# A routing table with 32-byte entries, filled later from other buffers, in a fused attention and expert kernel

## The chip, the cores and the metric

The kernel runs on one core of a Trainium2 chip. The core has five instruction streams: TensorE (PE, with its weight loads as PEld), VectorE (DVE), ScalarE (ACT), GpSimd (POOL) and SyncE (SP, which here only issues transfers), and 16 DMA engines that all of them share. The metric is the time of the program on the device in microseconds, as the median of several runs.

## The reference, cut to what matters

Four sequences of 512 tokens with 256 features. A gated cross attention with 16 heads comes first, then a gated layer of 8 experts, where each token goes to the one expert with the highest gate probability.

```python
x = x + tanh(g_xattn[0]) * attention(layernorm(x), ctx, ctx, adj, mask, Wq, bq, Wk, bk, Wv, bv, Wo, bo)

def ffn(h):                                   # h = layernorm(x), 2048 tokens of 256 features
    p = softmax(h @ gate_w.T)                 # 8 experts
    e, w = argmax(p), max(p)
    out = 0
    for k in range(8):
        y = relu(h @ w1[k] + b1[k]) @ w2[k] + b2[k]
        out += where(e == k, y * w, 0)
    return out

x = x + tanh(g_ffn[0]) * ffn(layernorm(x))
```

## The kernel before

**The attention loop.** Four passes, one for each sequence (B = 4), of 64 steps each (TILES = 64). A step handles one tile of 128 queries by 512 keys of one head: TensorE makes the scores (L931), VectorE adds the mask and takes the row extreme (L1577), GpSimd (three steps in four, L681) or ScalarE (the fourth, L1246) shifts them, TensorE transposes the tile four steps later (L942), ScalarE takes the exponential (L1220), and TensorE weighs the values (L954). There are six score buffers. The order of everything that is woven between the steps is written out by hand as step numbers. The first ten steps (LAG = 10) run ahead of the passes. Queries and keys reach their stacked layout by 64 KB transfers that SP and ScalarE issue (L352); the scores of step 8, 16 and 24 of the first pass each wait for the next group of these (`s_first`).

**The tail of a pass.** Attention rows are projected, added to x and normalised in `rows` (L1405 to L1436), a buffer of 2 by 512 floats in each partition that is first written at step 31 or so of the first pass. SP stores them to `x1_d` and `xn_d` in HBM. Then VectorE routes 512 tokens: the expert of each, its weight, and its place in a table.

**The slot table.** `slot_d` in HBM has 8 regions of 2048 entries, one region for each expert. An entry is a token number and that token's weight, 8 bytes in all. GpSimd fills the table before the loop with "no token" (L596 to L601) out of a buffer `empty` of its own, and waits for the fill at L714. In each pass it then writes 128 entries at a time by an indirect transfer, a scatter: `pair` holds the entries and `posi` their places (`to_slots`, L643). The first pass carries places outside the table and writes nothing; passes two to four write the first 1536 tokens; the last 512 are written after the loop in four more scatters, two and two. Tokens of one expert get neighbouring entries.

**The expert phase.** The 2048 tokens make 23 tiles of at most 128 tokens of one expert. Five of them (EARLY = 5) are known before the last 512 tokens are routed. SP waits for all scatters of the loop, then loads their entries (L493 to L496), 128 entries of 8 bytes to 128 partitions, and GpSimd gathers the rows by those numbers (`early_normed`, `early_x`). Before these loads SP waits for VectorE's `base_i` (L1545) at L489 and issues three weight loads of 1 MB (`early_w1`). The other 18 tiles (LATE = 18) follow the same way after the last scatter: SP waits for `base_i` (L1755) and for the scatters, and loads the entries (L518); GpSimd copies the numbers to `lidx` (L744) and gathers the normalised rows (L746) and the x rows (L752); TensorE turns them (L1095), multiplies by w1 (L1118) and w2 (L1128); GpSimd scatters 128 finished rows of 1 KB to the output (L673, L758). TensorE's program puts the first turn of a late tile between the two halves of the second product of the fifth early tile (`early_y`, L1054), which the wait at L1093 orders:

```python
sp.wait_ge(r_eid, 1)
sp.wait_ge(r_scat, (B + 1) * (16 * QT))
for v in range(2):
    load_slots(v, v)
```

Of the kernel before, what the change touches and what calls it, by code (L numbers as in the profile page):

```python
# [10 lines left out]
I32 = mybir.dt.int32  # L11
ds = bass.ds

P = 128
# [11 lines left out]
def build(nc, x, ctx_in, mask, g_xattn, g_ffn, adj, Wq, bq, Wk, bk, Wv, bv, Wo, bo,  # L26
          gate_w, w1, b1, w2, b2, out):
    B, S, E = x.shape
    X, _, DFF = w1.shape
    D = P // PAIRS  # L30
    H = E // D
    QT = S // P
    EC = E // P
    FC = DFF // P
    TOK = B * S
# [9 lines left out]
    EOUT = 4  # L45
    assert LATE % 2 == 0
    HG = 4
    NG = H // HG
    QH = 2
    GROUPS = QH * NG  # L50
    QPG = QT // QH
    TPG = QPG * HG
    TILES = GROUPS * TPG
    HALF = S // QH
    VW = 32
    HALF_ORDER = (0, 2, 1, 3)
    NQ = P // (HG * D)
    assert (D, H, E, S, NQ) == (16, 16, 256, 512, 2)
# [105 lines left out]
    with ExitStack() as st:  # L164
        def sb(name, shape, dt=F32):
            return st.enter_context(nc.sbuf_tensor(name, shape, dt))

        def sem(name):
            return st.enter_context(nc.semaphore(name))
# [45 lines left out]
        rows = sb("rows", [P, 2, 2 * E])  # L215
# [22 lines left out]
        mv2 = sb("mv2", [P, 2, 2])  # L238
        rstd2 = sb("rstd2", [P, 2])
        ids = sb("ids", [P, B + 1, QT], I32)  # L240
        pair = sb("pair", [P, QT, 2], I32)
        posi = sb("posi", [P, QT], I32)
        empty = sb("empty", [P, TOK * X // P, 2], I32)
        slots = sb("slots", [P, SLOTS_R, 2], I32)
        eid = sb("eid", [P, SLOTS_R], I32)
        base_i = sb("base_i", [P, SLOTS_R], I32)
# [25 lines left out]

        x1_d = nc.dram_tensor("x1_d", [TOK + 1, E], F32, kind="Internal").ap()
        xn_d = nc.dram_tensor("xn_d", [TOK + 1, E], F32, kind="Internal").ap()
        slot_d = nc.dram_tensor("slot_d", [X * TOK + P, 2], I32, kind="Internal").ap()

        x_v = x.rearrange("b (t p) e -> b p t e", p=P)
        c_v = ctx_in.rearrange("b (t p) e -> b p t e", p=P)
# [15 lines left out]
        t_x, t_out = ([sem(f"{n}{k}") for k in range(2)] for n in ("t_xres", "t_out"))  # L294
        s_adj, s_perm, s_issued = sem("adj"), sem("perm"), sem("issued")
        s_first = [sem(f"first{g}") for g in range(NG)]
        r_fill = sem("r_fill")
        s_eps, t_eps, s_half = sem("eps"), sem("t_eps"), sem("half")
        s_md = [sem("md0"), sem("md1")]
        (t_rinv, t_attn, t_atT, t_x1, t_stat, t_mv, t_rstd, t_row, t_x2T, t_rowfree, r_dve, t_ones) = [  # L300
# [6 lines left out]
        r_slots = [sem("r_slots0"), sem("r_slots1")]  # L307
        (f_xt, f_xgT, f_h, f_hT, f_y, f_tmp, f_out, f_gi) = [
            sem("f_" + n) for n in ("xt", "xgT", "h", "hT", "y", "tmp", "out", "gi")]
        e_dve, e_eid, e_slots, e_idx = (sem("e_" + n) for n in ("dve", "eid", "slots", "idx"))  # L310
# [60 lines left out]
        def _(sp):  # L371
# [121 lines left out]
            sp.wait_ge(r_scat, B * (16 * QT))  # L493
            for s in range(EARLY):
                at = sp.value_load(base_i[0:1, s:s + 1], min_val=0, max_val=X * TOK)
                sp.dma_start(slots[:, s], slot_d[ds(at, P), :]).then_inc(e_slots, 16)  # L496
            sp.wait_ge(s_score, last * TILES + 6 * TILES // 8)
            for e in range(X // 2, X, 2):
                load_w2(e)
# [12 lines left out]
            def load_slots(j, v, after=None):  # L512


                at = sp.value_load(base_i[0:1, ds(j + EARLY, 1)], min_val=0, max_val=X * TOK)
                if after is not None:
                    sp.wait_ge(f_xt, after + EARLY)
                sp.dma_start(slots[:, ds(j + EARLY, 1), :].rearrange("p s a -> p (s a)"),  # L518
                             slot_d[ds(at, P), :]).then_inc(r_slots[v], 16)

            def load_w1(j, v, after=None):

# [23 lines left out]
        def _(po):  # L546
# [46 lines left out]
            po.memset(o_sb[:, :, 1, :], 1.0).then_inc(t_ones, 1)  # L593
            po.memset(logit[:], 0.0).then_inc(t_ones, 1)

            po.memset(empty[:, :, 0], TOK).then_inc(r_init, 1)  # L596
            po.memset(empty[:, :, 1], 0).then_inc(r_init, 1)
            po.memset(zrow, 0.0).then_inc(r_init, 1)
            po.wait_ge(r_init, 3)
            po.dma_start(slot_d[0:X * TOK].rearrange("(p s) a -> p s a", p=P), empty[:]).then_inc(r_fill, 16)  # L600
            po.dma_start(slot_d[X * TOK:], empty[:, 0]).then_inc(r_fill, 16)  # L601
            for d in (x1_d, xn_d):
                po.dma_start(d[TOK:TOK + 1, :], zrow).then_inc(r_fill, 16)

# [29 lines left out]
            def pairs(b, call):  # L634

                if call <= B:
                    po.tensor_copy(pair[:, :, 0], ids[:, ds(b, 1), :].rearrange("p b t -> p (b t)")).then_inc(r_ids, 1)
                po.wait_ge(r_ids, b + 1)
                po.wait_ge(r_wt, call + 1)
                wait_apart(po, r_pair, call + 1)  # L640
# [36 lines left out]
            def step(b, n, last=False):  # L677
                if (n < TILES or not last) and not shift_on_act(n, last):
                    m = n % TILES % NB
                    wait_apart(po, s_masked, b * TILES + n + 1)  # L680
                    po.tensor_scalar(prob[:, m], prob[:, m], -1.0, negmax[:, m:m + 1], ALU.mult, ALU.add  # L681
                                     ).then_inc(s_shpool, 1)
                if n in OUT_RSTD[last]:
                    tail_rstd(b, OUT_RSTD[last][n])
                if n == SLOT_STEPS[last][0]:
                    pairs(b, b)
                if n in SLOT_STEPS[last]:
                    to_slots(SLOT_STEPS[last].index(n))
                if n == SCATTERED_STEP[last]:
                    slots_written(b)  # L690
                if n in LATE_MASK_STEPS:
                    if b > 0 and LATE_MASK_STEPS[n] == QT // 2:
                        wait_apart(po, s_masked, b * TILES)
                    mask(b, LATE_MASK_STEPS[n])
                if last:
                    if n == INDEX_STEP:
                        early_index()
                    if n in NORMED_STEPS:
                        early_normed(NORMED_STEPS.index(n))
                    return  # L700
                if n == RSTD_STEP and b + 2 < B:
                    norm(b + 2)
                if n in CAST_STEPS:
                    i, what, m = CAST_STEPS[n]
                    cast(b, i, int(what == "next k"), m)
                if n in SPLIT_STEPS:
                    i, what, m = SPLIT_STEPS[n]
                    split(int(what == "next k"), m, b + 1)
                if n in MASK_STEPS:
                    if MASK_STEPS[n] == 0:  # L710
                        wait_apart(po, s_masked, b * TILES + TILES // 2)
                    mask(b + 1, MASK_STEPS[n])

            po.wait_ge(r_fill, 64)  # L714
            for n in range(LAG):
                step(0, n)
            for b in range(B - 1):
                for n in range(LAG, LAG + TILES):
                    step(b, n)
# [629 lines left out]
        def _(ve):  # L1349
# [35 lines left out]
            def tail_use(b, i, what, k):  # L1385
                o = sp_bank[i % 2]
                if what == "heads":
                    u = k % 2
                    o4 = o[:].rearrange("p (h w) -> p h w", w=VW)
                    ve.wait_ge(s_m, ready(b, i))  # L1390
                    ve.reciprocal(rinv[:, u], o4[:, :, D]).then_inc(t_rinv, 1)
                    ve.wait_ge(t_rinv, b * 4 + k + 1)
                    ve.tensor_tensor(attn[:, u].rearrange("p (h d) -> p h d", d=D), o4[:, :, 0:D],
                                     rinv[:, u].rearrange("p (h o) -> p h o", o=1).to_broadcast([P, H, D]),
                                     ALU.mult).then_inc(t_attn, 1)
                    ve.wait_ge(t_attn, b * 4 + k + 1)
                    ve.sem_inc(s_md[i % 2], 1)
                if what == "out":
                    u = k % 2
                    r = rows[:, u]  # L1400
                    ve.wait_ge(s_m, ready(b, i))
                    ve.wait_ge(t_x[u], b * 32 + (8 * (k - u) + 16))

                    ve.wait_ge(t_rowfree, b * 4 + k + 1)
                    ve.tensor_tensor(r[:, 0:E], o[:, 0:E], bob[:], ALU.add).then_inc(s_md[i % 2], 1)  # L1405
                    ve.wait_ge(s_md[i % 2], free(b, i) + 1)
                    ve.scalar_tensor_tensor(out=r[:, 0:E], in0=r[:, 0:E], scalar=tg[:, 0:1], in1=xres[:, u],
                                            op0=ALU.mult, op1=ALU.add).then_inc(t_x1, 1)
                if what == "gate":
                    ve.wait_ge(s_m, ready(b, i))  # L1410
                    t = (k[0] + 2) % 4
                    ve.tensor_copy(logit[:, t:t + len(k), :].rearrange("p t x -> p (t x)"),
                                   o[:, 0:len(k) * X]).then_inc(s_md[i % 2], 1)
                if what == "rank":
                    ve.wait_ge(s_m, ready(b, i))
                    if b < B:
                        place_tokens(b, i, o, b)
                    else:
                        if k == 1:
                            first = LAST_TAIL.index(("rank", 0)) + LAST_SHIFT  # L1420
                            ve.wait_ge(s_md[first % 2], free(B, first) + 1)
                        place_tokens(b, i, o, b + k, *RANKED[k])
                        place_rest(b, b + k, *RANKED[k])
# [23 lines left out]
            class Links:  # L1447

                k = 0
# [52 lines left out]
            class Early:  # L1502

                k = 0
# [164 lines left out]
            ve.wait_ge(s_vinit, 2)  # L1669
            ve.wait_ge(s_const, 19)  # L1670
            ve.wait_ge(t_ones, 2)
            ve.wait_ge(r_fill, 64)
            ve.sem_inc(t_rowfree, 2)
            ve.sem_inc(r_free, 1)
            ve.sem_inc(s_osb, 2)
# [127 lines left out]
```

## Time and profile before

| | |
|---|---|
| median of 3 runs | 562.48 us (561.35 to 563.74) |
| the profiled execution | 560.88 us, of which the span from the first to the last instruction is 558.9 us |
| busy share of the span | PE 95%, PEld 73%, ACT 55%, DVE 54%, POOL 53% |
| TensorE's mean granted clock | 0.992 of full speed |
| DMA | 77.23 MB, mean 138 GB/s |

Times in the trace are microseconds from the start of the span. A row of the timeline has start, duration, engine, line, operation, output and input, and the number of instructions merged into it; in square brackets stands the idle time of the engine before it and what ended that. A row of the chain of waits has start, duration and the work that the end of the program hung on at that time.

### The profile page before, as it was taken

Reading aid. Unit: us, or ns where it says so; the run is one execution under the profiler, and the core shown is the slowest. Engines: PE = TensorE matmul, PEld = TensorE weight load, DVE = VectorE, ACT = ScalarE, POOL = GpSimd, SP = SyncE. Lnnn points to the kernel's source line nnn. Section 1 sums busy time; section 2 is a strip of 40 time slices with the busy share of each in tenths; the row PEclk is TensorE's granted clock in tenths of the full one; section 3 lists DMA queues with packets and bytes.
Section 4 is the critical chain, followed back from the end, with each engine's and each line's share of the span. In section 5 each row is a group of like instructions: output and inputs, shape, how many; then the busy total and the mean of one; then the engine's idle time right before and its main releaser. Section 6 shows DMA issues by size and latency. Waiting matters only on the chain.

```text
span 558.9 us, 13305 instructions
## 1 busy us (share of the span) xinstructions
PE 530.5 (95%) x4123; PEld 407.6 (73%) x4124; DVE 302.2 (54%) x923; ACT 308.8 (55%) x678; POOL 296.8 (53%) x423
## 2 busy tenths in 40 slices
PE   8999999999999998999999999889988999999997
PEld 5577667667666666666677666558977999999996
DVE  2676577976677975667885878844420211111111
ACT  4366678675678654778675676563232333333332
POOL 5444567665566673468484556556124444444451
PEclk9999999999999998999999999999998999999999
DMA  8633525401315510204530066599326556555560
GB/s 291 189 114 104 186 65 187 146 21 38 114 39 187 153 41 1 77 9 153 180 77 2 18 201 216 168 305 310 87 79 219 195 159 214 182 192 198 203 203 2
DMA packets 51392, 77.23 MB, mean 138 GB/s; under 512 B 9944, under 2 KB 34600, under 8 KB 51208
## 3 DMA queue, kind: packets, MB, share of 16 engines
q1 hardware_dynamic: 46600, 67.72, 37.5%
q0 software_dynamic: 4096, 8.29, 5.1%
q8 instruction: 29, 0.48, 0.5%
q10 hardware_dynamic: 640, 0.52, 0.3%
q14 instruction: 27, 0.22, 0.2%
HBM read 52.76 MB, written 7.89 MB: 109 GB/s over the span
## 4 chain that ended last, share of the span: by engine, by line
PE 50%; DMA 5%; DVE 3%; issue 2%; SPq 1%; ACT 1%; POOL 1%; DVEq 0%; POOLq 0%; ACTq 0%
PE bank L1118 12%; PE bank L1128 11%; PE bank L942 8%; PE bank L954 5%; PE bank L931 4%; DMA slot_d<-pair,posi 3%; PE bank L1032 2%; PE bank L1054 2%; DVE prob L1577 2%; PE bank L869 1%; PE bank L834 1%; PE bank L915 1%; DMA slots<-slot_d 1%; DMA rows<-xn_d,lidx 1%; PE bank L1095 1%
## 5 line engine op out<-in xcount | busy, mean ns | idle before, releaser
L1577 DVE CUSTOM_DVE_ANT_0 prob<-bank,adjm 128x512 f32<-128x512 f32 x256 | 172.6, 688 | 75.3 <-issue 43.7
L1220 ACT ACTIVATE pt<-bank 128x512 f32<-128x512 f32 x256 | 152.0, 596 | 93.7 <-PE bank L942 87.8
L681 POOL TENSOR_SCALAR prob<-prob,negmax 128x512 f32<-128x512 f32 x190 | 132.5, 700 | 125.5 <-DVE negmax L1577 119.1
L942 PE MATMUL bank<-ident,prob 128*128 128x128 f32 x1024 | 155.0, 274 | 3.8 <-ACT pt L1220 2.5
L942 PEld LDWEIGHTS bank<-ident,prob 128*128 128x128 f32 x1024 | 124.7, 141 | 40.8 <-issue 12.8
L1290 ACT ACTIVATE adjm<-bank,colsm 128x128 f32<-128x128 f32 x184 | 52.6, 368 | 104.5 <-PE bank L1118 85.1
L931 PE MATMUL bank<-w2s 128*128 128x512 bf16 x256 | 97.5, 381 | 9.5 <-DVE negmax L1577 7.3
L954 PE MATMUL bank<-pt,vals 128*32 128x256 f32 x1024 | 68.3, 385 | 1.5 <-issue 0.7
L1118 PEld LDWEIGHTS bank<-xT,pt 128*128 128x128 f32 x576 | 67.2, 192 | 0.9
L1118 PE MATMUL bank<-xT,pt 128*128 128x128 f32 x576 | 67.2, 275 | 0.0
L1128 PE MATMUL bank<-w2s,adjm 128*128 x288 | 65.1, 379 | 0.0
L1128 PEld LDWEIGHTS bank<-w2s,adjm 128*128 128x128 f32 x288 | 53.3, 190 | 6.5
L1246 ACT ACTIVATE prob<-prob,negmax 128x512 f32<-128x512 f32 x66 | 47.4, 719 | 12.8 <-DVE negmax L1577 11.4
L931 PEld LDWEIGHTS bank<-w2s 128*128 128x128 bf16 x256 | 25.5, 100 | 32.8 <-DVE negmax L1577 15.8
L1772 DVE SCALAR_TENSOR_TENSOR cT<-bank,slots,rows 128x256 f32<-128x256 f32 x18 | 8.7, 484 | 66.0 <-PE bank L1128 66.0
L954 PEld LDWEIGHTS bank<-pt,vals 128*32 128x32 f32 x1024 | 27.0, 109 | 23.4 <-issue 10.7
L1765 DVE SCALAR_TENSOR_TENSOR rows<-maski,slots,rows 128x256 f32<-128x256 f32 x18 | 8.7, 484 | 46.3 <-DMA rows<-x_d,lidx 34.6
L643 POOL DMA_INDIRECT slot_d<-pair,posi x20 | 21.0, 1048 | 18.7 <-DVE posi L1500 12.3
L744 POOL COPY lidx<-slots 128x1 int32<-128x1 int32 x18 | 4.6, 255 | 49.4 <-DMA slots<-slot_d 49.3
L758 POOL DMA_INDIRECT out_y<-cT,lidx x18 | 18.3, 1015 | 15.9 <-DVE cT L1772 11.1
L746 POOL DMA_INDIRECT rows<-xn_d,lidx x18 | 18.2, 1009 | 14.3 <-POOL lidx L744 14.3
L608 POOL TENSOR_TENSOR adjm<-adjr,maski 128x512 f32<-128x512 f32 x16 | 20.6, 1289 | 2.2 <-ACT maski L1209 2.2
(194 smaller groups left out, 628.2 us busy)
## 6 DMA issues: line engine op xcount, KB each, us to landing
pt<-in_L_ffn_w SPq DMA_DIRECT2D x19, 1024.0 KB, 4.9
w2s<-parts SPq DMA_DIRECT2D x96, 128.0 KB
w2s<-in_L_ffn_w SPq DMA_DIRECT2D x8, 1024.0 KB, 9.8
maski<-in_mask_Bx1xSxS_ik SPq DMA_DIRECT2D x4, 1024.0 KB, 5.7
w2s<-parts SPq DMA_DIRECT2D x56, 64.0 KB, 2.1
xres<-in_x SPq DMA_DIRECT2D x18, 128.0 KB, 2.5
x_d<-rows SPq DMA_DIRECT2D x18, 128.0 KB
xn_d<-rows SPq DMA_DIRECT2D x18, 128.0 KB
```

Source lines behind the costliest of these rows:

```text
L608: po.tensor_tensor(adjm[:, qt], adjr[:, qt], maski[:, qt].bitcast(F32), ALU.subtract).then_inc(s_adjm, 1)
L643: po.indirect_dma_start(slot_d, bass.IndirectOffsetOnAxis(ap=posi[:, t:t + 1], axis=0), pair[:, t], None, bounds_check=X * TOK - 1, oob_is ...
L681: po.tensor_scalar(prob[:, m], prob[:, m], -1.0, negmax[:, m:m + 1], ALU.mult, ALU.add).then_inc(s_shpool, 1)
L931: pe.matmul(sc_bank[m][:], q, k, start=True, stop=True).then_inc(s_score, 1)
L942: mm = pe.transpose(tr_bank[n % NTB][:, c * P:(c + 1) * P], prob[:, n % TILES % NB, c * P:(c + 1) * P], ident[:])
L954: mm = pe.matmul(pv_bank[32 * j:32 * j + 32, (g % 2) * HALF:(g % 2 + 1) * HALF], vals[:, c, hg * HG + j, :], pt[:, g % 2, c, j, :], start= ...
L1118: mm = pe.matmul(h_bank(u, c), w1s[:, v, k, c * P:(c + 1) * P], xgT[:, u, k], start=k == 0, stop=k == EC - 1)
L1128: mm = pe.matmul(y_bank(u), hT[:, u, c], w2s[:, ds(e, 1), c, :].rearrange("p x e -> p (x e)"), start=c == 0, stop=c == FC - 1)
L1220: act.activation(pt[:, g % 2, :, j, q2 * P:(q2 + 1) * P], tr_bank[c % NTB][:].rearrange("p (c q) -> p c q", c=QT), ACT.Exp).then_inc(s_cac ...
L1246: act.activation(prob[:, m], prob[:, m], ACT.Identity, scale=-1.0, bias=negmax[:, m:m + 1]).then_inc(s_shact, 1)
L1290: act.activation(hT[:, u, c], h_bank(u, c), ACT.Relu, bias=b1c[:, ds(e * FC + c, 1)]).then_inc(f_hT, 1)
L1577: ve.tensor_tensor_reduce(out=prob[:, m % NB], in0=sc_bank[m % NS][:], in1=adjm[:, qt], scale=-1.0, scalar=BIG, op0=ALU.add, op1=ALU.min, ...
```

## The change

An entry of `slot_d` grows from 2 to 8 integers, of which two are used as before; `pair` grows with it, and its other six columns are set to zero once. Loads of entries take the first two integers of each, so they read with a stride of 32 bytes where they read a contiguous block. The fill is 512 KB in place of 128 KB. It comes from the `rows` buffers, seen as 128 entries of 8 integers in each partition, in place of a buffer of its own. It is set and issued by GpSimd behind the first ten steps of the attention loop, in place of ahead of the loop. It has a semaphore of its own, `r_filled`: VectorE waits for it before it first writes `rows`, and GpSimd before the first scatter. The wait for the two other small stores ahead of the loop counts 32 in place of 64.

```diff
+    ENTRY = 8
...
-        pair = sb("pair", [P, QT, 2], I32)
+        pair = sb("pair", [P, QT, ENTRY], I32)
...
-        empty = sb("empty", [P, TOK * X // P, 2], I32)
+        empty = rows[:].rearrange("p u e -> p (u e)").rearrange("p (s a) -> p s a", a=ENTRY).bitcast(I32)
...
-        slot_d = nc.dram_tensor("slot_d", [X * TOK + P, 2], I32, kind="Internal").ap()
+        slot_d = nc.dram_tensor("slot_d", [X * TOK + P, ENTRY], I32, kind="Internal").ap()
...
-                sp.dma_start(slots[:, s], slot_d[ds(at, P), :]).then_inc(e_slots, 16)
+                sp.dma_start(slots[:, s], slot_d[ds(at, P), 0:2]).then_inc(e_slots, 16)
...
-                             slot_d[ds(at, P), :]).then_inc(r_slots[v], 16)
+                             slot_d[ds(at, P), 0:2]).then_inc(r_slots[v], 16)
...
-            po.memset(empty[:, :, 0], TOK).then_inc(r_init, 1)
-            po.memset(empty[:, :, 1], 0).then_inc(r_init, 1)
             po.memset(zrow, 0.0).then_inc(r_init, 1)
-            po.wait_ge(r_init, 3)
-            po.dma_start(slot_d[0:X * TOK].rearrange("(p s) a -> p s a", p=P), empty[:]).then_inc(r_fill, 16)
-            po.dma_start(slot_d[X * TOK:], empty[:, 0]).then_inc(r_fill, 16)
+            po.wait_ge(r_init, 1)
...
                 if n == SLOT_STEPS[last][0]:
+                    if b == 0:
+                        po.wait_ge(r_filled, 32)
                     pairs(b, b)
...
-            po.wait_ge(r_fill, 64)
+            po.wait_ge(r_fill, 32)
             for n in range(LAG):
                 step(0, n)
+            po.memset(empty[:, :, 0:1], TOK).then_inc(r_init, 1)
+            po.memset(empty[:, :, 1:], 0).then_inc(r_init, 1)
+            po.memset(pair[:, :, 2:], 0).then_inc(r_init, 1)
+            po.wait_ge(r_init, 4)
+            po.dma_start(slot_d[0:X * TOK].rearrange("(p s) a -> p s a", p=P), empty[:]).then_inc(r_filled, 16)
+            po.dma_start(slot_d[X * TOK:], empty[:, 0]).then_inc(r_filled, 16)
...
+                    if b == 0 and k == 0:
+                        ve.wait_ge(r_filled, 32)
                     ve.wait_ge(t_rowfree, b * 4 + k + 1)
                     ve.tensor_tensor(r[:, 0:E], o[:, 0:E], bob[:], ALU.add).then_inc(s_md[i % 2], 1)
...
-            ve.wait_ge(r_fill, 64)
+            ve.wait_ge(r_fill, 32)
```

## Rows read from the trace of the kernel before

**Rows 1.** The page's chain of waits, shares of the span by line.

```profile
PE bank L1118 12%; PE bank L1128 11%; PE bank L942 8%; PE bank L954 5%; PE bank L931 4%; DMA slot_d<-pair,posi 3%; PE bank L1032 2%; PE bank L1054 2%; DVE prob L1577 2%; PE bank L869 1%; PE bank L834 1%; PE bank L915 1%; DMA slots<-slot_d 1%; DMA rows<-xn_d,lidx 1%; PE bank L1095 1%
```

**Rows 2.** Chain of waits, end of the last pass.

```profile
349.09 7.82 DMA slot_d<-pair,posi
...
362.14 5.32 DMA slots<-slot_d
...
370.57 1.09 PE bank L942 x8
```

**Rows 3.** Timeline of SP, end of the last pass.

```profile
354.16 0.39 SPq L486 DMA_DIRECT2D adjr<-in_L_ffn_w  x1
...
356.48 0.38 SPq L486 DMA_DIRECT2D xcin<-in_L_ffn_w  x1
357.64 4.84 SPq L496 DMA_DIRECT2D slots<-slot_d  x5
```

**Rows 4.** Chain of waits, from the last scatter into the loop over late tiles.

```profile
403.78 7.91 DMA slot_d<-pair,posi
...
412.52 1.74 DMA slots<-slot_d
...
415.44 5.09 DMA rows<-xn_d,lidx
...
420.57 0.69 PE bank L1095 x2
...
421.33 3.29 PE bank L1054 x8
...
428.41 3.46 PE bank L1128 x16
```

**Rows 5.** Timeline of TensorE, the first turn of a late tile.

```profile
420.57 0.69 PE L1095 MATMUL bank<-ident,rows 128*128 128x128 f32 x2 [3.80 <-DMA rows<-xn_d,lidx]
```

**Rows 6.** Windows: length, then busy us of PE, PEld, DVE, ACT, POOL, PEclk, DMA.

```profile
419.00:420.00 1.00, 0.00 (x0) 0.00 (x0) 0.00 (x0) 0.00 (x0) 0.71 (x1) 1.00 1.00 373
...
422.00:423.00 1.00, 1.00 (x4) 0.82 (x3) 0.00 (x0) 0.00 (x0) 0.28 (x1) 0.50 1.10 119
```

**Rows 7.** Timeline of VectorE: the two writes of base_i.

```profile
352.51 0.58 DVE L1545 TENSOR_SCALAR base_i<-bf 128x5 int32<-128x5 f32 x1
...
407.23 0.24 DVE L1755 TENSOR_SCALAR base_i<-bf,least 128x19 int32<-128x19 f32 x1
```

**Rows 8.** DMA view of 405 to 406.5, packets and issues; L758's landing.

```profile
DMA packets 32, 0.00 MB, mean 1 GB/s; under 512 B 32, under 2 KB 32, under 8 KB 32
...
out_y<-cT,eidx POOLq DMA_INDIRECT x1, 7.2
...
DMA to landing us min/median/max: 2.1/3.5/6.5
```

**Rows 9.** Loads of entries between 345 and 370: issue to landing.

```profile
DMA to landing us min/median/max: 5.3/7.0/8.8
```

**Rows 10.** Timeline of GpSimd: the fill ahead of the loop, and step 9 to 12.

```profile
12.77 0.21 POOL L596 MEMSET empty<- 128x128 int32 x1
...
13.68 0.83 POOL L600 DMA_DIRECT2D slot_d<-empty  x1 [0.31 <-POOL atT L598]
14.51 0.56 POOL L601 DMA_DIRECT2D slot_d<-empty  x1
...
39.47 1.49 POOL L681 TENSOR_SCALAR prob<-prob,negmax 128x512 f32<-128x512 f32 x2 [0.28 <-DVE negmax L1577]
44.89 0.69 POOL L681 TENSOR_SCALAR prob<-prob,negmax 128x512 f32<-128x512 f32 x1 [3.93 <-DVE negmax L1577]
```

**Rows 11.** Timeline of TensorE (transposes of step 10, scores of step 16) and SP.

```profile
46.63 0.60 PE L942 MATMUL bank<-ident,prob 128*128 128x128 f32 x4
...
49.75 0.38 PE L931 MATMUL bank<-w2s 128*128 128x512 bf16 x1
...
18.51 38.48 SPq L352 DMA_DIRECT2D w2s<-parts  x56
```

More of the change, by code:

```diff
@@ L296, in build @@
         s_first = [sem(f"first{g}") for g in range(NG)]
-        r_fill = sem("r_fill")
+        r_fill, r_filled = sem("r_fill"), sem("r_filled")
         s_eps, t_eps, s_half = sem("eps"), sem("t_eps"), sem("half")
```

## The prediction

> **What bounds the kernel now.** I read the busy shares first: TensorE works for 95% of the span and nothing else reaches 60% (the table above). So a change that touches no matmul can gain only where TensorE stands still, and the chain of waits shows where the program's end hangs on something else. Grouped by line it is TensorE nearly throughout, but it has one entry that the change is about: the scatter into the slot table, 3% of the span [rows 1]. In order of time that entry is two pieces, 7.82 us at the end of the last pass and 7.91 us before the late tiles [rows 2, 4]. A share in the chain is not yet a gain: the next wait behind each piece has to be looked up.
>
> **The first piece is worth nothing.** SP waits there for the scatter, which lands at 349.09 + 7.82 = 356.91. But before that SP issues three weight loads, the last at 356.48, and each takes it (356.48 - 354.16)/2 = 1.16 us. The first load of entries was issued at 357.64, just 1.16 us after the last weight load [rows 3]. SP didn't wait; the scatter came in as SP arrived. If it lands earlier, SP still comes from `base_i` and three loads, and what follows (the entry loads, 5.32 us, then the index copy, the gathers and TensorE at 370.57 [rows 2]) keeps its time. Gain 0.
>
> **The second piece has TensorE behind it.** The last scatter is issued at 403.78 and lands 7.91 us later, at 411.69. SP then issues the load of entries at 412.52, 0.8 us later; it lands after 1.74 us, the gather of rows is issued at 415.44 and lands after 5.09 us, and TensorE turns those rows at 420.57 [rows 4]. TensorE stood still before it for 3.80 us, from 416.77 [rows 5]. During that stillness the granted clock still reads 1.00 (2.4 GHz), and after it 0.50 (1.2 GHz) [rows 6]: so the eight matmuls of L1054 behind it took 3.29 us, where sixteen of the same shape in the loop take 3.46 us, 1.73 for eight [rows 4].
>
> **What else SP waits for there.** `base_i` is ready at 407.23 + 0.24 = 407.47 [rows 7]. At the first place SP's next transfer came 354.16 - 353.09 = 1.07 us after `base_i` [rows 3, 7]. So with the scatter gone from the path the entry load goes out at about 408.54 in place of 412.52: 3.98 us earlier at most. The gather then lands at 416.55, and TensorE is free at 416.77. All 3.80 us of stillness go, if the scatter lands by about 408, which is 4.1 us after its issue.
>
> **What the scatter will cost with 32 bytes.** This is the disputed term; no scatter of 32 bytes is in the trace. Near rows: the scatters of 8 bytes take 7.82 and 7.91 us [rows 2, 4], though the packets of the last one fall between 405 and 406.5, within 2.7 us of its issue [rows 8]. The five microseconds after that pass behind the engines' packets. The output scatter issued behind it, at 405.09, moves 128 rows of 1 KB, 128 times the bytes, but lands after 7.2 us, at 412.3, only 0.6 us after the slots: it seems held up by them. Later output scatters land after 3.5 us in the median (2.1 to 6.5), beside 1 MB weight loads that ours does not have beside it [rows 8]. So the size of the transfer is not what costs: the smallness of the single write is, or that several of them fall into one stretch of memory (128 bytes hold 16 entries of one expert). With 32 bytes both causes are weaker by four. The bounds are 3.5 us and 7.9 us; a price below 3.5 brings no more, since `base_i` limits, and one over 7.9 has no row for it (both shapes are 128 single writes from 128 partitions). I take about 3.5, the row of a scatter whose single writes are large, because the extra time follows the smallness of the write and not the bytes.
>
> The Trainium skill speaks on both sides of this. "DMA: Bandwidth & Descriptors", Specifications, says that below 512 bytes the engine reads, modifies and writes back; by that a write of 32 bytes costs what one of 8 does and the change gains nothing (the second rival below). "Collectives: The Full Stack", Rules for kernel authors, says that 32-byte alignment prevents such a read-modify-write; by that the full gain stands. The trace agrees with both that 8 bytes are slow, and shows nothing between 8 bytes and 1 KB.
>
> **The sum at this place.** The stillness: 3.80 us. The clock: from the turn to the end of L1054 it is 421.33 + 3.29 - 420.57 = 4.05 us now. At full clock the eight matmuls take 1.73, and ahead of them stands the turn with the register load behind it, 421.33 - 420.57 = 0.76 if that load hides under nothing, 0.35 (half of 0.69) if it does: 2.49 or 2.08. I take 2.49, so 1.56 us. Together 5.36 us. Behind it come the first late weights, issued by SP 2.6 us behind the entries and moving with them, and the gathers of the third tile; both move 3.98 us, TensorE 5.36. TensorE doesn't wait at any later turn in the chain [rows 1], so some slack is there; without any the gain would be 3.98. I take 5.3 us.
>
> **The fill, moved.** Ahead of the loop GpSimd loses two memsets and two issues (0.21 x 2 + 0.83 + 0.56 = 1.8 us [rows 10]); but the first scores wait for the stack loads that SP begins at 18.51 [rows 11], so I count 0. Behind step 9 it gets: a memset of 128 elements (0.21), one of 896 (7 x 0.21 = 1.5 at most), a small one (0.2), the gap of 0.31 and the issues 0.83 + 0.56: 3.6 us [rows 10]. Queued behind them is the shift of step 10, the second of the pair that ended at 40.96; it would end at 44.6, and TensorE wants it at 46.63 [rows 11]. The next shift waits for VectorE until 44.89 anyway, after 3.93 us of idleness [rows 10]. So cover is there and it costs 0; without the cover it would be 3.6 us. The 512 KB of the fill take 512 KB / 373 GB/s = 1.4 us of all DMA engines [rows 6]. They fall on SP's stack loads, 56 in 38.48 us or 0.69 us each: the fortieth goes out at about 45.3 and its group is needed at 49.75 [rows 11]. Two to three microseconds of slack remain: 0. The two waits for `r_filled` stand at step 31 and step 54 of the first pass, 20 and 40 steps behind the issue: 0. The strided entry loads have the same 128 pieces of 8 bytes: 0, with the rival below.
>
> **How this stands to the runs.** The profiled execution took 560.88 us, so it would become 555.6. The median of the three runs is 562.48, 1.6 us more; it becomes 557.2. The runs lie within 2.4 us of each other; 0.5% is 2.8 us, about what a measurement of this kernel can tell from no change.
>
> **The rivals.**
> - *The 32-byte write is cheaper, but not enough.* If what costs is neighbours in one stretch of memory, a quarter of them still meet. With a landing between 4.5 and 7 us, the entry load moves 0.9 to 3.4 us; with the middle, 5.9, the gain is 2.0 us of stillness and the clock's 1.56 (the stillness left, 1.8 us, is well below the one after which the clock fell): 3.5 us, 559.0. For it: two causes can't be told apart here. Against: nothing in the rows.
> - *The change doesn't do what it says.* A 32-byte write still costs what an 8-byte write does. Then the scatter lands at 411.7 as before and all else is hidden: 562.5. For it: the rows have no scatter below 1 KB that is fast.
> - *The strided entry loads become slower.* The place is the end of the last pass: the last of five loads lands after 5.32 us among weight loads at full DMA rate, GpSimd waits for it with the shifts behind it, and TensorE waits for those [rows 2, 9]. Each extra microsecond there is one on the end. Against it: the pieces stay 128 of 8 bytes. With a scatter that gains nothing it decides from 2.8 us on, half of 5.32 more: 565.3. With the full gain of 5.3 it would need 8.1.
>
> **How the numbers follow.** Full gain 0.57, part of it 0.18, no effect 0.17, slower 0.08. The predicted time is the first: 557.2, by itself 555.5 to 558.8. The range reaches over the second case and to the edge of the third, 555.2 to 561.6; left out are most of "no effect" and the slow case. Faster by over 0.5%: the first and three quarters of the second, 0.70; within: 0.22; slower: 0.08.
>
> **What would show it.** In the profile after, the last scatter should leave the chain: SP waits for `base_i`, the entry load goes out near 408.5 on this clock, the turn at L1095 has no idle time before it, the clock reads 1.00 through, and L1054's second half takes 1.7 us. The scatter at the end of the last pass may stay or go without effect. GpSimd's idle time behind step 10 should hold the fill, with no wait of TensorE at the transposes of step 10 or the scores of step 16 and 24. The prediction is wrong if that scatter still lands after more than 7 us, if the turn still waits as long for another reason, or if entry loads near 362 take longer than 5.3 us.

## The result and the profile after

The changed kernel takes 553.54 us (median of 4 runs, 552.32 to 555.0), the kernel before beside it 561.91 (4 runs, 560.54 to 563.74): ratio 0.9854, 95% interval 0.983 to 0.9878, so 8.4 us less. The direction was forecast, the size was not: 557.2 was predicted, and the result lies 1.7 us under the range's lower end. The profiled executions differ by less: 560.88 against 554.23, spans 558.9 and 552.3. Both the 6.6 us between those spans and the 1.8 us beyond them need an explanation.

The page's chain of waits after, by line. The entry that the change is about, 3% of the span in [rows 1], is gone:

```profile
PE bank L1123 12%; PE bank L1133 11%; PE bank L947 8%; PE bank L959 5%; PE bank L936 4%; DVE prob L1584 2%; PE bank L1037 2%; PE bank L1059 2%; PE bank L839 1%; PE bank L920 1%; PE bank L874 1%; DMA rows<-xn_d,lidx 1%; PE bank L909 1%; PE bank L901 1%; PE bank L1100 1%
```

The place before the late tiles, where the gain was expected, in four views of the kernel after. First the chain of waits, which answers to [rows 4]:

```profile
405.92 1.78 DMA slots<-slot_d
408.10 0.78 issue
408.87 6.31 DMA rows<-xn_d,lidx
416.00 1.99 PE bank L1059 x8
417.99 3.57 PE bank L1123 x32
```

The timeline of VectorE and that of TensorE [rows 5, 7]:

```profile
404.90 0.23 DVE L1762 TENSOR_SCALAR base_i<-bf,least 128x19 int32<-128x19 f32 x1
```

```profile
415.23 0.44 PE L1100 MATMUL bank<-ident,rows 128*128 128x128 f32 x2 [0.80 <-DMA rows<-xn_d,lidx]
```

And the windows (length, busy us of PE, PEld, DVE, ACT, POOL, granted clock, DMA share, GB/s), to set beside [rows 6]:

```profile
416.00:420.00 4.00, 4.00 (x28) 3.79 (x29) 0.91 (x2) 0.25 (x2) 0.98 (x1) 1.00 0.82 223
```

The entry load goes out 0.79 us after `base_i` and no longer waits for a scatter. TensorE stands still for 0.80 us in place of 3.80, its clock stays at 2.4 GHz, and the eight matmuls behind the turn take 1.99 us in place of 3.29. This is the place as predicted, worth 3.00 + 1.30 = 4.3 us. The table below has 3.7 us for the whole end: the other 0.6 us are lost between the last exponential, which comes 2.9 us earlier, and `base_i`, which comes 2.3 us earlier.

The fill in its new place, timeline of GpSimd [rows 10]. The shift of step 10 ends at 44.50:

```profile
40.10 0.33 POOL L716 MEMSET rows<- 128x128 int32 x1
40.27 0.90 POOL L717 MEMSET rows<- 128x896 int32 x1
...
42.56 0.67 POOL L720 DMA_DIRECT2D slot_d<-rows  x1 [1.33 <-issue]
43.22 0.56 POOL L721 DMA_DIRECT2D slot_d<-rows  x1
43.80 0.70 POOL L678 TENSOR_SCALAR prob<-prob,negmax 128x512 f32<-128x512 f32 x1
```

To find what the place before the late tiles doesn't explain, I set the 256 exponentials of ScalarE (L1220 before, L1225 after) beside each other, one for each step of the loop. Worked out from their starts in the two traces:

```
                                          before    after   difference
first exponential                          33.16    33.17     +0.01
steps 16 to 24                             11.55    12.27     +0.72
steps 56 to 64                              9.66    10.01     +0.35
steps 128 to 136 (third pass begins)       15.63    12.03     -3.60
steps 232 to 255                           32.60    32.30     -0.30
last exponential to the end of the span   186.20   182.54     -3.66
```

All other steps agree within 0.1 us. So a second place, from 204 to 219 us on the clock of before, gave 3.6 us, and nothing in the prediction speaks of it. The timelines of ScalarE there, before:

```profile
207.00 0.60 ACT L1220 ACTIVATE pt<-bank 128x512 f32<-128x512 f32 x1 [0.83 <-issue]
210.55 0.60 ACT L1220 ACTIVATE pt<-bank 128x512 f32<-128x512 f32 x1 [2.96 <-PE bank L942]
```

and after, where the two run back to back:

```profile
208.05 1.25 ACT L1225 ACTIVATE pt<-bank 128x512 f32<-128x512 f32 x2 [0.83 <-PE bank L947]
```

Before, ScalarE stops for 2.96 us. The timeline of TensorE has a wait for it:

```profile
211.30 0.63 PE L942 MATMUL bank<-ident,prob 128*128 128x128 f32 x4 [1.60 <-ACT pt L1220]
```

and then the clock falls (windows of before, columns as above):

```profile
208.00:212.00 4.00, 2.40 (x23) 1.20 (x15) 3.28 (x10) 1.45 (x3) 2.32 (x4) 1.00 0.00 0
212.00:216.00 4.00, 3.75 (x12) 3.13 (x12) 1.47 (x5) 1.61 (x4) 1.89 (x3) 0.57 0.00 0
```

What ScalarE waited for stands in its row: TensorE's transposes (`PE bank L942`). The chain of waits of before has the moment:

```profile
208.94 1.59 PE bank L942 x4
210.53 0.02 issue
210.55 0.03 ACT pt L1220
```

A signal here is an increment of a semaphore, and the trace records when one arrives. The transpose that ScalarE needed ends at 207.61, and TensorE's signal arrives at 210.53. (Ends of matmuls are modelled in the profile, so the matmul itself may have been late and not only its signal, but TensorE's next matmuls start in their usual order.) Five signals of TensorE that were due from 207.61 to 209.70 arrive together, from 210.53 to 210.84. VectorE, which waits for two of TensorE's signals, goes on at 210.78. SyncE waits for a store of `rows` to `xn_d`, and that signal too arrives late, at 210.48. SyncE's waits, before and then after, where the store no longer is what it waits for:

```profile
SPq L428 <- DMA xn_d<-rows: 9.6, 1, 9.6
```

```profile
SPq L429 <- ACT x2T L1197: 2.2, 1, 2.2
```

From the store's issue to its last signal that the trace has, before takes 10.1 us and after 1.8. Between 206.54 and 210.46 the trace of before records no signal of any engine. Some records are missing there, for VectorE and GpSimd went on releasing each other meanwhile; but the three engines that waited go on just when the late signals arrive. So ScalarE stopped because signals of TensorE arrived late, at a time when those of a store did as well.

A fetch of code is slow there too. The DMA view of 202 to 204 us has packets, MB, and the time they took as a share of 16 engines, that is of 32 us. Before, and then after:

```profile
q8 instruction: 1, 0.02, 11.8%
```

```profile
q8 instruction: 1, 0.02, 3.0%
```

It is one packet of 16 KB on a queue whose kind the profile gives as "instruction": it fetches engines' code. Before it takes 3.77 us (203.40 to 207.17), after 0.96. It starts between the third scatter of that pass (199.2) and the fourth (205.4). In the whole trace of before 11 such packets are slow (over 1.9 us on q8, over 0.9 on q14), 10 of them next to slot scatters that write; after, none.

### The profile page after: what moved, and what is told of

Read it like the earlier page. It is cut to its first block, busy times and chain, and to the rows that moved or that the text cites. A ratio compares the mean times of both kernels' runs of the same rounds, so it can differ in the third digit from the quotient of the medians.

```text
span 552.3 us, 13307 instructions
## 1 busy us (share of the span) xinstructions
PE 526.5 (95%) x4123; PEld 404.7 (73%) x4124; DVE 302.2 (55%) x923; ACT 309.0 (56%) x678; POOL 297.6 (54%) x424
## 4 chain that ended last, share of the span: by engine, by line
PE 52%; DVE 4%; issue 2%; DMA 1%; ACT 1%; POOL 0%; DVEq 0%; SPq 0%; POOLq 0%; ACTq 0%
PE bank L1123 12%; PE bank L1133 11%; PE bank L947 8%; PE bank L959 5%; PE bank L936 4%; DVE prob L1584 2%; PE bank L1037 2%; PE bank L1059 2%; PE bank L839 1%; PE bank L920 1%; PE bank L874 1%; DMA rows<-xn_d,lidx 1%; PE bank L909 1%; PE bank L901 1%; PE bank L1100 1%
## 5 line engine op out<-in xcount | busy, mean ns | idle before, releaser
L1225 ACT ACTIVATE pt<-bank 128x512 f32<-128x512 f32 x256 | 152.1, 596 | 88.8 <-PE bank L947 82.6
```

Source lines behind the costliest of these rows:

```text
L1225: act.activation(pt[:, g % 2, :, j, q2 * P:(q2 + 1) * P], tr_bank[c % NTB][:].rearrange("p (c q) -> p c q", c=QT), ACT.Exp).then_inc(s_cac ...
```

## The experiments

The theories that I set against each other. **A**: a single write under 32 bytes is slow and holds up whatever else moves. **B**: the gain comes from the fill's new place. **C**: the stop near 207 us was chance. **D**: not the size of a write is slow, but several writes into one stretch of memory. **E**: crowded writes hold up a fetch of code, ScalarE waits for it, TensorE behind it; **F**: that loss belongs to the scatters' place, whatever fetch stands beside. **G**: the loss comes from the table's entries being late. **H** and **I**: at the end SyncE's wait for the landing is the loss, or the slowing of all that moves beside. The signals above speak against the middle of E, that ScalarE waits for code; the runs test its two ends.

"The step table" is the one above. The kernel before ran beside each batch: 557.83 us (19 runs) beside the first four, 558.56 (29) beside the second, 558.11 (21) beside the third, each batch on a chip of its own.

| kernel | median us | ratio to before, 95% | steps 128 to 136 | end | last scatter lands | slow fetches | store's signal |
|---|---|---|---|---|---|---|---|
| before (first profile) | | | 15.63 | 186.2 | 7.91 | 11 | 10.1 |
| after (first profile) | 553.54 | 0.9854 (0.983 to 0.9878) | 12.03 | 182.5 | 2.13 | 0 | 1.8 |
| e1_early_fill | 553.42 | 0.9915 (0.9885 to 0.9945) | 12.04 | 182.4 | 1.96 | 0 | 1.8 |
| e2_entry8 | 558.57 | 1.0004 (0.9983 to 1.0025) | 13.32 | 187.0 | 7.44 | 10 | 9.1 |
| e3_entry16 | 553.49 | 0.9918 (0.9889 to 0.9947) | 12.02 | 182.4 | 2.30 | 3 | 4.6 |
| e4_write8of32 | 554.43 | 0.9932 (0.9908 to 0.9956) | 12.04 | 184.2 | 1.97 | 2 | 2.6 |
| f1_before_later | 557.20 | 0.9975 (0.9946 to 1.0003) | 12.04 | 187.3 | 6.90 | 10 | 4.0 |
| f2_dummy8 | 560.64 | 1.004 (1.0014 to 1.0066) | 12.52 | 183.4 | 1.96 | 1 | 5.4 |
| f3_dummy32 | 560.01 | 1.002 (0.9994 to 1.0045) | 12.51 | 185.2 | 1.96 | 0 | 1.6 |
| f4_after_again | 553.08 | 0.9901 (0.9864 to 0.9938) | 12.03 | 182.5 | 1.97 | 0 | 1.8 |
| g1_after_later | 554.15 | 0.9921 (0.9891 to 0.9951) | 12.04 | 184.4 | 1.96 | 0 | 1.8 |
| g2_entry64 | 554.21 | 0.9932 (0.9903 to 0.9961) | 12.04 | 183.3 | 1.97 | 0 | 1.8 |
| g3_end8 | 555.81 | 0.9957 (0.9934 to 0.998) | 12.04 | 186.3 | 1.96 | 2 | 1.8 |
| g4_end32 | 554.26 | 0.9925 (0.9897 to 0.9953) | 12.02 | 185.7 | 1.96 | 0 | 1.8 |

"End" is from the last exponential to the end of the span, "lands" from the issue of the last slot scatter to the last event of its semaphore that the trace has. "Store's signal" is the same for the store to `xn_d` that SyncE issues near 200 us. All columns behind the ratio are of one profiled execution each. In e4, f1, f3, g1, g3 and g4 the end holds a fall of the clock to half between 368 and 384 us (windows), right behind the last pass.

**e1_early_fill**: the changed kernel without the fill's new place. The edit, in words:

```diff
+ fill of slot_d from the row buffers, ahead of the loop
- the same six lines behind the first steps
```

> Entries of 32 bytes, but the fill stands where it was before (ahead of the loop, though out of the row buffers). Theory A (single writes under 32 bytes are slow, and hold up whatever else moves, code for the engines included): the fill's place gives nothing, 552 to 555 us against the changed kernel's 553.5; it may even be 1 us better, since the changed kernel lost 1.05 us in steps 26 to 64, right after its late fill. Rival B (the gain comes from the fill's new place): back to about 562. Both traces: last slot scatters land in about 2 to 4 us by A.

Measured: 553.42 us, as low as the changed kernel with its late fill. B falls.

**e2_entry8**: the changed kernel with entries of 8 bytes (the fill then takes a part of the row buffers, and the third memset goes).

```diff
-    ENTRY = 8
+    ENTRY = 2
```

> Entries of 8 bytes, fill late as in the changed kernel. Theory A: no gain, 561 to 563.5 us; last scatter lands in about 7.9 us again, the first entry loads follow it, and the fetches of code right after the scatters of passes 2 to 4 take 2 to 4 us again. Rival B: 553 to 555. Rival C (the 3.6 us around 210 us was a chance event of the one profiled execution of the kernel before, and only the second place is worth something): this run shows no stall at 207 to 211 us, and the time is about 558.

Measured: 558.57 us, no gain, 10 slow fetches. The chain of waits has the scatter again:

```profile
400.66 7.44 DMA slot_d<-pair,posi
408.93 1.73 DMA slots<-slot_d
```

The timeline of ScalarE shows the stop again, one exponential earlier, and TensorE's timeline a wait of 1.53 us behind it, so C falls as well:

```profile
208.24 1.08 ACT L1224 ACTIVATE pt<-bank 128x512 f32<-128x512 f32 x2 [3.24 <-remote]
```

```profile
208.98 0.63 PE L946 MATMUL bank<-ident,prob 128*128 128x128 f32 x4 [1.53 <-ACT pt L1224]
```

The signals are late again: none is recorded from 205.60 to 208.21, then TensorE's arrive at 208.21 to 208.52 and the store's last at 208.23, and ScalarE, VectorE and SyncE go on between 208.24 and 208.28. But here the step table loses 1.3 us and not 3.6, for the windows show that the clock does not fall there:

```profile
212.00:216.00 4.00, 4.00 (x25) 3.36 (x24) 1.67 (x5) 0.61 (x2) 0.59 (x1) 1.00 0.00 0
```

**e3_entry16**: `ENTRY = 4`, entries of 16 bytes.

> Entries of 16 bytes, fill late. Theory A with a limit at 32 bytes: nearly as slow as 8 bytes, 560 to 563 us, landing 7 to 8 us. If the cost falls with the number of writes that share a stretch of memory (rival D, neighbours in one stretch wait for each other): about halfway, 556 to 559, landing 5 to 6 us.

Measured: 553.49 us, the whole gain, where A said nearly none and D about half. The last scatter lands after 2.30 us; in the second pass 2.97, against 4.76 (e2) and 2.14 (32 bytes). The store's signal takes 4.6 us, half of e2's 9.1. Two entries in 32 bytes do cost, but little, and `base_i` hides it.

**e4_write8of32**: the entries stand 32 bytes apart, and each write covers 8 of them (shortened; the bound on the places is scaled too).

```diff
-  indirect_dma_start(slot_d, ...(ap=posi[:, t:t + 1]), pair[:, t], ...)
+  indirect_dma_start(slot_d.rearrange("n (c a) -> (n c) a", a=2), ...(ap=posi[:, t:t + 1]), pair[:, t, 0:2], ...)
-  posi = posf + dead
+  posi = (posf + dead) * 4.0
```

> Entries stand 32 bytes apart as in the changed kernel, but each write covers only their first 8 bytes (the position is counted in 8-byte units). Theory A (the size of the single write decides): 560 to 563 us, landing near 7.9 us. Rival D (neighbours that share a stretch of 32 bytes or more decide): no two writes share 32 bytes any more, so 553 to 555, landing as in the changed kernel.

Measured: 554.43 us, the last scatter lands after 1.97 us. The writes are those of e2, 128 of 8 bytes each, and only their distance differs. A falls, D stands.

**f1_before_later**: the kernel before, the scatters moved away from the fetch.

```diff
-  SLOT_STEPS = ((54, 59, 62, 67), ...)
+  SLOT_STEPS = ((54, 59, 67, 69), ...)
```

> The kernel before, entries of 8 bytes side by side, with the third and fourth slot scatter of each of the first three passes issued five and two steps later, so that the fetch of code that starts near 203 us meets no scatter. Theory E (writes that crowd one stretch of memory hold up the fetch of code, ScalarE then waits for it, and TensorE behind it): that fetch is back at 1 to 1.5 us, and the loss of 1.3 to 3.6 us between steps 128 and 136 is gone, so 1 to 3 us below the kernel before; a fetch near 296 us may be hit in its place. Rival F (the loss at steps 128 to 136 is that of the scatters' own place, whatever fetch stands beside): the loss only moves a few steps, and the time is that of the kernel before.

Measured: 557.20 us, 1.4 less, with an interval that just includes no change. The loss at steps 128 to 136 is gone. The fetch in the DMA view of 202 to 204 still took 2.03 us, and ended at 204.1:

```profile
q8 instruction: 1, 0.02, 6.3%
```

and ScalarE ran on (timeline):

```profile
206.13 1.25 ACT L1220 ACTIVATE pt<-bank 128x512 f32<-128x512 f32 x2 [0.83 <-PE bank L942]
```

F falls. This trace has no stretch of over 0.9 us without signals between 200 and 212 us, and TensorE's arrive within 0.03 us of the transposes' ends, though the third scatter, issued at 204.50, lands as late as 208.75. The store's signal takes 4.0 us. So it was not enough that crowded writes were under way; what else must come together with them isn't shown.

**g1_after_later**: the same move in the changed kernel.

> The control of the moved scatters: the changed kernel (32 bytes apart) with the third and fourth scatter five and two steps later. Theory E (in the kernel before, the move helped only because it took crowded writes away from a fetch of code): nothing to take away here, 552.5 to 554 us, the step table within 0.1 us of the changed kernel's. If it gains 1.4 us here too, the move is worth something by itself and says nothing on fetches.

Measured: 554.15 us, no gain; steps 128 to 136 take 12.04 as without the move. So the move helps only where writes crowd.

**f2_dummy8** and **f3_dummy32**: in the changed kernel a second scatter behind each of the first three passes' own, into a table that nobody reads, crowded or apart.

> The changed kernel, and behind each slot scatter of the first three passes a second one of the same rows, 8 bytes side by side, into a table that nothing reads. Theory E: the loss between steps 128 and 136 comes back (1 to 4 us), with a fetch of 2 to 4 us near 203 us, while the end after the last pass stays as in the changed kernel: 555 to 558 us. Rival G (what cost time there was the real table's entries being late for somebody): no loss, 553 to 555.

> The same second scatters, 32 bytes apart: the control. Theory E: fetches stay near 1 us and the step table shows no loss at steps 128 to 136; 553 to 555 us, the instructions of GpSimd being hidden. If this one is as slow as its twin, it is the number of scatters and not the crowding.

Measured: 560.64 and 560.01 us, 6.7 and 6.9 us slower in the loop than f4, nearly step for step alike. Twelve more scatters cost this, crowded or apart; that it is their issues on GpSimd, which has its shifts behind them, is argued, and I had called them hidden. The stop near 207 did not come back: the fetch there began 1.0 us after the crowded scatter at 203.5 and took 1.39 us. But crowded writes into a table that nobody reads did hold up others: the store's signal took 5.4 us beside them and 1.6 in the control, a fetch at 283.7 took 2.41 us against 1.10.

**f4_after_again**: the changed kernel, unaltered.

> The changed kernel unaltered, beside the kernel before on another chip. The three variants with entries 16 or 32 bytes apart gained only 3.4 to 4.4 us there, against the 8.4 us of the first measurement. If the gain depends on how often TensorE's clock falls in the kernel before (granted mean 0.991 to 1.000 among its runs), this one has 0.991 to 0.994 here, with 5 us. The 1.05 us that the changed kernel lost by step 64 should be absent, if it was chance, as in all four variants; present, if the late fill or this very program causes it.

Measured: 553.08 against 558.56 us, 5.5 us less. The loss of 0.72 us at steps 16 to 24 is not in this execution: f4 takes 11.56 us there, the kernel before 11.55. But g2 and g3, whose fill is late as well, lose 1.1 and 0.3 us at the same steps, and in these two and in the first profile of the changed kernel ScalarE waits there for a stack load, which it does in no other profile (timeline of after):

```profile
61.03 0.69 ACT L1189 ACTIVATE parts<-bank,colsm 128x512 bf16<-128x512 f32 x1 [1.24 <-DMA w2s<-parts]
```

So it comes in three of nine executions with a late fill of 512 KB or more, and in none of the other five; that the fill causes it isn't shown. Steps 56 to 64 take 10.01 again, so those 0.35 us stay; e1 and e2 have them too, so neither the late fill nor the size of the entry makes them.

**g2_entry64**: `ENTRY = 16`.

> Entries 64 bytes apart, the fill in two halves out of the row buffers. If a stretch of 32 bytes is all that neighbours must not share, nothing more comes: 552.5 to 554.5 us, last scatter 1.9 to 2.2 us, no fetch above 1.9 us. If the stretch were 64 bytes, this one would be faster than the changed kernel by what two entries in one stretch still cost, as 16 against 32 bytes: under 0.5 us, so only the landings (2.97 us at 16 bytes in the second pass, 2.14 at 32) could show it.

Measured: 554.21 us; the second pass lands in 2.15 us as with 32 bytes. Nothing more comes.

**g3_end8** and **g4_end32**: the changed kernel with two more scatters behind its last two, crowded or apart, which no one waits for.

> The changed kernel, and behind its last two scatters two more of the same rows, 8 bytes side by side, into a table that nothing reads and nobody waits for before the kernel's end. Theory H (the end's loss is mainly the wait of SyncE for the slow landing itself): the entry loads are issued as before and only land later by what they share with the crowded writes, 0 to 1.5 us; 553 to 555 us. Rival I (the crowded writes slow whatever moves beside them, and that is the loss): entry load and gather take 3 to 5 us longer, TensorE stands still and its clock falls, 556 to 559 us.

> The control: the same two further scatters, 32 bytes apart. Both theories: 553 to 554.5 us; what it loses against the changed kernel is the price of two more issues on GpSimd ahead of the first gather.

Measured: 555.81 and 554.26 us. SyncE issues the entry loads at 406.60 and 405.41, and GpSimd copies the first index (timelines, crowded and then apart)

```profile
412.23 0.19 POOL L755 COPY lidx<-slots 128x1 int32<-128x1 int32 x1 [5.80 <-DMA slots<-slot_d]
```

```profile
407.22 0.18 POOL L755 COPY lidx<-slots 128x1 int32<-128x1 int32 x1 [1.31 <-DMA slots<-slot_d]
```

5.6 and 1.8 us later: an entry load that waits for no scatter is held up for 3.8 us by crowded writes beside it, as I has it and H has not. But the program's end hardly follows. The gather behind it, in the chain of waits of the crowded twin

```profile
413.24 2.91 DMA rows<-xn_d,lidx
```

lands faster than the 6.31 us of the changed kernel, TensorE stands still for 0.72 us (there 0.80), and its clock does not fall there. The 555.81 us lie between the two ranges, 0.8 above H's and 0.2 below I's. Neither theory stands as it was put. The control's DMA view has the output scatter issued behind them landing after 2.6 us, where [rows 8] have 7.2:

```profile
out_y<-cT,eidx POOLq DMA_INDIRECT x1, 2.6
```

## Why the prediction was wrong, point by point

**The first piece is worth nothing.** Right. SyncE's timeline after has the last weight load and the entry loads 1.16 us apart, as in [rows 3], though the scatter now lands after 4.05 us in place of 7.82:

```profile
353.63 0.38 SPq L487 DMA_DIRECT2D xcin<-in_L_ffn_w  x1
354.79 4.85 SPq L497 DMA_DIRECT2D slots<-slot_d  x5
```

The last steps of the loop gained 0.3 us, but e2 with its 8-byte entries gained them too, so they don't come from the scatter.

**The second piece.** Right in its chain, a little too large. `base_i` ends 2.34 us earlier than before (405.13 against 407.47), so the entry load at 405.92 is one at 408.26 on the old clock; 408.54 was said. Of the 5.36 us, 4.3 came. The gather landed after 6.31 us and not 5.09, and left 0.80 us of stillness; the turn and the half product behind it took 2.76 us where 2.49 were taken. In the profiles without a fall of the clock between 368 and 384 us the end takes 182.4 to 183.4 us with entries of 16 bytes or more (six kernels, median 182.5), and 186.2 and 187.0 with 8 (before, e2): 4.1 us between the middles.

**What the scatter costs with 32 bytes.** 3.5 us were taken and 2.13 measured; as was said, less than 3.5 brings no more. The reason given first, the smallness of the single write, is wrong (e4); the one named beside it, several writes in one stretch, is right, though the stretch is not the 128 bytes of the prediction: nothing is gained beyond 32 (g2). That the output scatter was held up by the slots is borne out: it lands after 2.6 us in g4. The Trainium skill's "DMA: Bandwidth & Descriptors", Specifications, says that the DMA does a read-modify-write below 512 bytes. Here 8 bytes land in 1.97 us with 32 bytes between them and in 7.44 without, so the measurement decides against size as the cause. "Collectives: The Full Stack", Rules for kernel authors, of the same skill asks for buffers aligned to 32 bytes, to prevent a read-modify-write. The runs fit that number, without telling 32 from a little more or less: two entries in 32 bytes cost little (e3), four cost all of it (e2).

**The fill, moved; the strided loads.** Right for GpSimd and the entry loads: the shift of step 10 ended at 44.50 (44.6 was said), an entry load took 1.78 us (1.74 before), and e1 with the early fill is no slower or faster. The slack of two to three microseconds for the stack loads did not hold in each execution: ScalarE waited 1.24 us for one in the first profile.

**The step that failed** is the one behind "what bounds the kernel now": it took the chain's two pieces for all that the scatters cost, and so put the scatters of the passes at nothing without a reason. The chain counts only who waits for the scatter's own semaphore. The scatters of the passes stand in no chain, and yet beside them signals of TensorE and of a store came up to 3 and 8 us late, and ScalarE, VectorE and then TensorE stopped: 1.3 us (e2), 3.6 with the fall of the clock that followed in the profiled execution. The row was there to be seen: TensorE's clock falls twice in the trace of before ahead of its last two microseconds, and the prediction deals with one of the two.

**How this stands to the runs** failed too: it carried the gain of one execution over to the median. Of the 3.7 us between 557.2 and 553.5, 1.4 lie between the profiled executions (555.6 forecast, 554.23 measured). The other 2.3 are this step: 1.6 us were added to the profiled execution, and the changed kernel's median lies 0.7 us below its own. The kernel before, measured 69 times beside the experiments, takes 556.1 us (9 runs) with a mean granted clock of 0.999 or more, and 559.9 (27 runs) at 0.993 or less. The changed kernel, 10 runs with f4's, has 552.4 at 0.999 or more (6 runs) and none below 0.995. So 3.7 us of the gain are there at full clock, and the rest comes with falls of the clock that the changed kernel mostly avoids. The 8.4 us came from a measurement in which before stood at 560.5 to 563.7; the later ones give 4.4 (e1, the same entries) and 5.5 us (f4). That f4's 5.5 us are near the 5.3 us of the forecast is luck: they are 4.1 us at the end and 1.3 in the loop, where all was expected at the end. Why before lay higher in the first measurement is open: its granted clock is known for the profiled run alone (0.992).

Also open is how crowded writes come to delay signals of TensorE, and why they did so at one place of the loop and not in f1 or f2. The slow fetch ran just before the one stop and into the other, but no run moves the fetch without the scatters, so it may be one more transfer that was held up and not a link. It was hardly ScalarE's code: the page of before has 29 packets on q8, and 8247 matmuls and weight loads of TensorE against 678 instructions of ScalarE.

## What to carry to other kernels

Scattered small writes that land side by side cost far more than their bytes here; setting the entries 16 to 32 bytes apart was enough, also for writes of 8 bytes (e4). And they cost third parties: look in the trace for any transfer or signal that takes longer beside them than elsewhere, not only for the waits on their own semaphore. Where an engine's wait ends long after the work that it waited for, see when the signal arrived, and what else arrived with it.

## What the runs showed of the hardware

- 128 writes of 8 bytes each, positions side by side: the last scatter landed in 7.91, 7.44 and 6.90 us. With 16 bytes between them 2.30, with 32 or 64 bytes 1.96 to 2.13, and with 32 bytes between writes of 8 bytes 1.97.
- A 16 KB fetch of code takes 0.9 to 1.7 us elsewhere (one of 2.23 aside) in the trace of before, and up to 3.77 beside such writes; an entry load 5.6 us in place of 1.8.
- Beside such writes the last signal of a store came 10.1 us (before), 9.1 (e2), 4.0 (f1) and 5.4 us (f2) after its issue, 4.6 with entries 16 bytes apart, 2.6 with writes of 8 bytes 32 apart (e4), and 1.6 to 1.8 in the other eight profiles. A signal of TensorE came 2.9 us after the modelled end of its matmul in before, with no signal recorded for 3.9 us.
- A stop of TensorE of 1.60 us was followed by the clock's fall to half in one execution; one of 1.53 us, in e2, was not.
